# Who splits the queries and keys: batch 0 by VectorE alone, batches 1 to 3 by ScalarE and GpSimd, with rooms of their own

### Which function is being tuned?

```python
h = weight[x]                                   # (4, 512, 192)
z = layernorm(h)                                # eps 1e-5
gx, mw = abs(z).max((0, 1)), abs(qkv_w).max(0)  # over all tokens: one scale per channel
cs = nearest_power_of_2(gx**0.35 / mw**0.65)
qkv = (z / cs) @ (qkv_w * cs).T + qkv_b
a = softmax(q @ k.T * 16**-0.5) @ v             # per head
h = h + a @ proj_w.T + proj_b
out = h + gelu(layernorm(h) @ w1.T + b1) @ w2.T # 192 -> 768 -> 192
```

### What does the change do?

Batch 0: VectorE makes `rest`, middle and lowest. Batches 1 to 3: ScalarE value and middle, GpSimd the rest. `qk32` gets its own room, and `rest` lies in three pieces of `z`. GpSimd makes the identity before the gathers, splits the first maxima ahead of batch 3's tiles, and copies unit 0's v there too. The low parts 5 to 7 of the weights (w1) move to three later places of VectorE's order. ScalarE's `max_rows` and TensorE's `turn_max(0)` come before batch 3's v. Stores and loads of the parts are reordered. Core of the diff:

```diff
-        qk32, rest = borrow(2, 0, QKT, SEQ), borrow(2, QKT * SEQ, QKT, SEQ)
+        qk32 = sb("qk32", [P, QKT, SEQ])
+        rest = [z[:, 0, 0:2, :].rearrange("p t c -> p (t c)"), z[:, 0, 2:4, :].rearrange("p t c -> p (t c)"),
+                z[:, 1, 2:4, :].rearrange("p t c -> p (t c)")]
...
-        BY_POOL = (2, 3)
+        BY_POOL = (1, 2, 3)
... (SyncE)
             load_first_unit()
             store_parts(0)
-            sp.wait_ge(stored[0][0], 16)
-            sp.wait_ge(stored[0][1], 16)
+            wait_stored(0, (0, 1))
             load_unit(0, 1)
             store_parts(1)
+            wait_stored(0, (2,))
+            load_unit(0, 2)
             store_parts(2)
-            sp.wait_ge(stored[0][2], 16)
-            load_unit(0, 2)
+            wait_stored(1, (0, 1))
+            load_unit(1, 0)
             store_parts(3)
...
+            load_unit(1, 1)
+            wait_stored(1, (2,))
+            load_unit(1, 2)
... (GpSimd)
+            gp.memset(ident[:, :], 0.0).then_inc(consts, 1)
...
             gp.wait_ge(ids_in, 16)
...
             gather(0)
-            gp.memset(ident[:, :], 0.0).then_inc(consts, 1)
...
-            for b in range(BATCH):
-                for tile in range(QKT):
-                    if b == BATCH - 1 and tile == QKT - 1:
-                        split_maximum(0)
-                    if b in BY_POOL:
-                        highest(b, tile)
-                        if tile:
-                            lowest(b, tile - 1)
-                    else:
-                        lowest(b, tile)
-                if b in BY_POOL:
-                    lowest(b, QKT - 1)
...
+            for b in BY_POOL:
+                if b == BATCH - 1:
+                    split_maximum(0)
+                    gp.wait_ge(v_taken, TT)
+                    gp.wait_ge(filled, FILLED)
+                    gp.wait_ge(late_in, 16 * 3)
+                    copy_v(0, 0)
+                for tile in range(QKT):
+                    highest(b, tile)
+                    if tile:
+                        lowest(b, tile - 1)
+                lowest(b, QKT - 1)
+            for g in range(1, GROUPS):
                 copy_v(0, g)
... (ScalarE)
+            def first_out():
+                for tile in range(QKT):
+                    act.wait_ge(qk_mm, tile + 1)
+                    value(0, tile, qk32[:, tile, :], qk_taken)
+                    value(0, tile, parts[:, 0, tile, 0, :], hi_first)
+                for t in range(TT):
+                    v_out(0, t)
+
+            def qkv_out(b):
                 for tile in range(QKT):
                     act.wait_ge(qk_mm, QKT * b + tile + 1)
-                    if not first:
-                        act.wait_ge(lo_done, QKT * (b - 1) + tile + 1)
-                    if b >= 2:
+                    if b == 1:
+                        act.wait_ge(lo_first, tile + 1)
+                    else:
+                        act.wait_ge(lo_done, QKT * (b - 2) + tile + 1)
                         act.wait_ge(stored[b % 2][tile], 16 * (b // 2))
...
+                    value(b, tile, qk32[:, tile, :], qk_taken)
+                    if b == 2 and tile == 0:
+                        smooth_hi(3)
+                    if tile:
+                        middle(b, tile - 1)
+                if b == BATCH - 1:
+                    max_rows(0, 0, first=True)
+                v_out(b, 0)
+                middle(b, QKT - 1)
+                for t in range(1, TT):
+                    v_out(b, t)
... (VectorE)
-            REST_OF = {(0, 0): (0,), (0, 1): (1,), (0, 2): (2,), (1, 0): (3,), (2, 0): (4, 5), (2, 1): (6,), (2, 2): (7,)}
+            REST_OF = {(0, 0): (0,), (0, 1): (1,), (0, 2): (2,), (1, 0): (3,), (2, 0): (4,)}
...
+            weight_rest(5)      # before the last two maxima of x
...
+            weight_rest(6)      # while GpSimd raises the maximum to its power
...
             smooth_lo(0)
-            def split(b, tile): ...
+            weight_rest(7)
+
+            def split_first(tile):
+                dve.wait_ge(qk_taken, tile + 1)
+                dve.wait_ge(hi_first, tile + 1)
+                dve.tensor_tensor(rest[tile], qk32[:, tile, :], parts[:, 0, tile, 0, :], ALU.subtract).then_inc(rest_first, 1)
+                dve.wait_ge(rest_first, tile + 1)
+                dve.tensor_copy(parts[:, 0, tile, 1, :], rest[tile]).then_inc(mid_first, 1)
+                dve.wait_ge(mid_first, tile + 1)
+                dve.tensor_tensor(parts[:, 0, tile, 2, :], rest[tile], parts[:, 0, tile, 1, :], ALU.subtract).then_inc(lo_first, 1)
...
+            smooth_lo(1)
+            for tile in range(QKT):
+                split_first(tile)
+            smooth_lo(2)
+            early = early_maxima(early, sum(EARLY[1]) + sum(EARLY[2][0:QKT]))
+            smooth_lo(3)
+            early = early_maxima(early, sum(EARLY[2][QKT:]) + sum(EARLY[3]))
             early_maxima(early, LEAD * TT - early)
... (TensorE)
-            pe.wait_ge(w_lo_done, WJ)
+            pe.wait_ge(w_lo_done, WJ - 3)
...
+                if b == BATCH - 1:
+                    pe.wait_ge(qk_taken, QKT * b + 1)
+                    turn_max(0)
+                if b == 0:
+                    pe.wait_ge(w_lo_done, WJ)
                 for t in range(TT):
...
-                    if b == BATCH - 1 and t == MAX_AFTER:
-                        pe.wait_ge(qk_taken, QKT * b + 1)
-                        turn_max(0)
```

More of the change, by code:

```diff
@@ L195, in decoder_layer @@
         hi_done, rest_done, mid_done, lo_done = (sem(n) for n in ("hi_done", "rest_done", "mid_done", "lo_done"))
+        hi_first, rest_first, mid_first, lo_first = (sem(n) for n in ("hi_first", "rest_first", "mid_first", "lo_first"))
         stored = [[sem(f"stored{i}_{j}") for j in range(QKT)] for i in range(2)]
@@ L244, in decoder_layer @@
         M_DMAS = 16
-        MAX_AFTER = 1
-        BY_POOL = (2, 3)
+        BY_POOL = (1, 2, 3)
         BEFORE_SCORES = 28
@@ L309, in store_parts @@
                 for tile in tiles:
-                    sp.wait_ge(lo_done, QKT * b + tile + 1)
+                    sp.wait_ge(lo_done if b else lo_first, QKT * max(b - 1, 0) + tile + 1)
                     sp.dma_start(qk_parts[b, tile].rearrange("n r s -> r n s"), parts[:, b % 2, tile, :, :]).then_inc(stored[b % 2][tile], 16)
@@ L325, in load_first_unit @@
             def load_first_unit():
-                for part, count in ((0, hi_done), (1, mid_done), (2, lo_done)):
+                for part, count in ((0, hi_first), (1, mid_first), (2, lo_first)):
                     for to, tile, pieces in ((QS[0][0], 0, Q_PART), (KS[0][0], 1, K_PART)):
@@ L333, in load_first_unit, with wait_stored @@
                                              parts[0:UNIT_CH, 0, tile, part, :]).then_inc(qk_in[0][0], 16)
+            def wait_stored(b, tiles):
+                for tile in tiles:
+                    sp.wait_ge(stored[b % 2][tile], 16 * (b // 2 + 1))
             load_first_unit()
             store_parts(0)
-            sp.wait_ge(stored[0][0], 16)
-            sp.wait_ge(stored[0][1], 16)
+            wait_stored(0, (0, 1))
             load_unit(0, 1)
             store_parts(1)
+            wait_stored(0, (2,))
+            load_unit(0, 2)
             store_parts(2)
-            sp.wait_ge(stored[0][2], 16)
-            load_unit(0, 2)
+            wait_stored(1, (0, 1))
+            load_unit(1, 0)
             store_parts(3)
-            for tile in range(QKT):
[L347 to L350, removed]
+            load_unit(1, 1)
+            wait_stored(1, (2,))
+            load_unit(1, 2)
+            for b in (2, 3):
+                wait_stored(b, range(QKT))
             for b in range(2, BATCH):
@@ L366, in _ @@
         def _(gp):
+            gp.memset(ident[:, :], 0.0).then_inc(consts, 1)
+            gp.memset(ident16[:, :], 0.0).then_inc(consts, 1)
+            gp.wait_ge(consts, 2)
+            for m in (ident, ident16):
+                gp.affine_select(out=m[:, :], in_=m[:, :], compare_op=ALU.not_equal, fill=1.0,
+                                 base=0, pattern=[[-1, P]], channel_multiplier=1).then_inc(consts, 1)
             gp.wait_ge(ids_in, 16)
@@ L443, in copy_v, with lowest, highest @@
                     ALU.add).then_inc(vu_ready, 1)
[L445 to L448, removed]
+            def lowest(b, tile):
+                gp.wait_ge(mid_done, QKT * (b - 1) + tile + 1)
+                gp.tensor_tensor(parts[:, b % 2, tile, 2, :], rest[tile], parts[:, b % 2, tile, 1, :],
+                                 ALU.subtract).then_inc(lo_done, 1)
+            def highest(b, tile):
+                gp.wait_ge(qk_taken, QKT * b + tile + 1)
+                gp.tensor_copy(parts[:, b % 2, tile, 0, :], qk32[:, tile, :]).then_inc(hi_done, 1)
+                gp.wait_ge(hi_done, QKT * (b - 1) + tile + 1)
+                gp.tensor_tensor(rest[tile], qk32[:, tile, :], parts[:, b % 2, tile, 0, :],
```

(37 more changed lines are left out.)

### What did one profiled run look like?

How to read it: one execution, slowest core, us unless ns; L and a number is a source line. 1 busy time by engine, 2 the same in 40 slices (tenths; PEclk the granted TensorE clock), 3 DMA queues, 4 the chain that set the end, 5 groups by cost and what they waited for, 6 DMA issues and landing times.

```text
span 301.7 us, 4364 instructions
## 1 busy us (share of the span) xinstructions
PE 262.4 (87%) x1518; PEld 150.9 (50%) x1518; DVE 206.1 (68%) x425; ACT 175.2 (58%) x247; POOL 80.8 (27%) x131
## 2 busy tenths in 40 slices
PE   0344488798699999999999999999998999999995
PEld 0333377565123332333333323333447998999995
DVE  2498679988388988898989898987475442551101
ACT  2447599554666877677677786776654604314130
POOL 5772015899410830201202202121121211020000
PEclk9996579999799999999999999999999999999999
DMA  4623203787655455232240000000000001010101
GB/s 93 166 78 72 74 21 104 225 259 213 200 145 133 124 140 147 59 96 74 54 123 4 0 3 4 0 2 4 0 2 1 0 2 52 2 52 0 52 2 52
DMA packets 17027, 21.36 MB, mean 71 GB/s; under 512 B 5238, under 2 KB 13774, under 8 KB 17006
## 3 DMA queue, kind: packets, MB, share of 16 engines
q1 hardware_dynamic: 16058, 19.37, 22.7%
q0 software_dynamic: 768, 1.57, 2.0%
q10 hardware_dynamic: 180, 0.15, 0.1%
HBM read 13.64 MB, written 6.29 MB: 66 GB/s over the span
## 4 chain that ended last, share of the span: by engine, by line
PE 68%; DVE 9%; ACT 8%; issue 6%; DMA 4%; POOL 4%; POOLq 0%; DVEq 0%; ACTq 0%
PE ps L1017 13%; PE ps L985 12%; PE ps L1006 12%; PE ps L1103 10%; PE ps L1092 9%; PE ps L1081 3%; PE ps L967 2%; PE ps L1064 2%; DMA h<-in_L_tok_weight_dram,ids 2%; DVE negmax L797 2%; PE ps L1032 2%; ACT prob L597 2%; ACT z L521 1%; ACT parts L603 1%; DMA QS<-mrows 1%
## 5 line engine op out<-in xcount | busy, mean ns | idle before, releaser
L797 DVE TENSOR_REDUCE negmax<-ps 128x1 f32<-128x512 f32 x192 | 123.0, 685 | 21.1 <-PE ps L985 20.6
L629 ACT ACTIVATE prob<-ps 128x1024 f32<-128x1024 f32 x96 | 93.0, 1021 | 37.8 <-PE ps L1006 37.8
L1017 PE MATMUL ps<-prob,VU 128*32 128x512 f32 x384 | 51.1, 604 | 0.0
L672 ACT ACTIVATE parts<-ps,b 128x512 f32<-128x512 f32 x24 | 16.5, 689 | 41.3 <-PE ps L1092 41.3
L985 PE MATMUL ps<-KS,QS 112*128 112x512 bf16 x96 | 30.7, 384 | 2.9 <-DVE negmax L797 2.7
L1103 PE MATMUL ps<-w,parts 128*128 128x192 f32 x192 | 32.2, 326 | 0.0
L1103 PEld LDWEIGHTS ps<-w,parts 128*128 128x128 f32 x192 | 31.1, 190 | 0.1
L400 POOL CAST mparts<-negmax 128x16 bf16<-128x16 f32 x12 | 2.4, 198 | 100.4 <-DVE negmax L797 81.8
L985 PE MATMUL ps<-hid_lo,hid_hi 112*128 112x512 bf16 x96 | 28.9, 382 | 0.0
L1006 PE MATMUL ps<-QS,KS 115*128 115x512 bf16 x96 | 26.2, 396 | 2.3 <-DMA QS<-mrows 2.0
L1006 PE MATMUL ps<-hid_hi,hid_lo 115*128 115x512 bf16 x96 | 24.9, 379 | 0.2 <-DMA hid_hi<-mrows 0.2
(11 more groups left out here) (141 smaller groups left out, 429.2 us busy)
## 6 DMA issues: line engine op xcount, KB each, us to landing
qk_parts<-parts SPq DMA_DIRECT2D x12, 384.0 KB, 3.7
hid_hi<-qk_parts SPq DMA_DIRECT2D x42, 64.0 KB, 2.2
hid_lo<-qk_parts SPq DMA_DIRECT2D x42, 64.0 KB, 2.2
QS<-qk_parts SPq DMA_DIRECT2D x35, 64.0 KB, 2.2
KS<-qk_parts SPq DMA_DIRECT2D x35, 64.0 KB, 2.2
out_dram<-h SPq DMA_DIRECT2D x4, 384.0 KB, 2.3
prob<-in_L_ffn_in_weight_dram SPq DMA_DIRECT2D x1, 576.0 KB, 5.9
w<-in_L_ffn_out_weight_dram SPq DMA_DIRECT2D x1, 576.0 KB, 5.1
```

The source lines that it names most:

```text
L629: act.activation(prob[:, kt, 2 * pair:2 * pair + 2, :], ps[:, 2 + 2 * pair:4 + 2 * pair, :], ACT.Exp).then_inc(p_ready, 1)
L672: act.activation(hid32[:, m, :], ps[:, 4 + m % 2, :], ACT.Gelu, bias=b1[:, m:m + 1]).then_inc(gelu_done, 1)
L797: dve.tensor_reduce(negmax[:, bass.ds(unit, 1), t, head].rearrange("p o -> p o"), ps[:, max_bank(TT * head + t, early), :], AX.X, ALU.max, ...
L1017: last = mm(ps[head * TILE_COLS:(head + 1) * TILE_COLS, 6, :], VU[g][:, kt, head, :], prob[:, kt, head, :], start=kt == 0, stop=kt == KT - 1)
```

### What were the times without the change?

| | |
|---|---|
| device time, median of 3 runs | 305.48 us (304.7 to 305.51) |
| the profiled execution's own time | 303.63 us |
| its span | 301.7 us |
| TensorE busy | 262.4 us (87%) |
| VectorE, ScalarE, GpSimd busy | 206.1, 175.2, 80.8 us |
| mean granted TensorE clock | 0.965 |
| lowest parts of batches 0 and 1 on GpSimd | 1.17 to 1.60 us each |
| first exponential of the loop | starts at 79.93 us |
| chain that ended last | PE 68%, DVE 9%, ACT 8%, issue 6%, DMA 4%, POOL 4% |

### Faster or slower?

Run time went up by 2.0%.

The changed kernel took 310.94 us (median of 4 runs, 310.12 to 312.08) against 305.5 us before: on record as 1.0199 times the time, 95% interval 1.0172 to 1.0226 (the two medians alone give 1.0178). It is slower.

A forecast was written before the change was run, and what follows sets the result against it. The prediction took the chain ahead of the attention loop as the bound, with GpSimd alone setting the splitting. Head 1.5 us plus splitting 1.5 us made 3.0 us off 305.5, hence 302.5 us, range 300.7 to 305.0.

The forecast's parts named there:

- GpSimd alone sets this chain: Splitting before the loop: GpSimd's work on batches 1 to 3, 8.9 us a batch from 48.9, runs end to end to 72.5.
- The forecast gain of 3.0 us: Whole kernel: 1.5 us from the head plus 1.5 us from the splitting, off 305.5 us.
- The maximum's rows: End of splitting: ScalarE's rows follow GpSimd's work to 73.8, and their 3.17 us DMA lands at 77.0 instead of 79.0.
- the loop's first exponential: Start of the attention loop: last middle, v copies and table load end near 78.3, exponential about 1.5 us before 79.93.
- The head: Before splitting: three w1 low parts move into later VectorE gaps, normalisation can start at 25.78, not 27.47; 1.5 us counted.
- the loop passes a shift on nearly whole: Attention loop: TensorE is busy 12.00 of 12.00 us, so an earlier start should reach the end nearly whole.
- The rival, subtractions on GpSimd stretched to 1.6 us: Splitting: 18 subtractions longer by 0.4 us beside ScalarE and VectorE add 7 us, giving 309.5 us; slower had chance 0.09.
- the 0.77 on faster: Whole kernel: chance given to a faster result; within 0.3% had 0.14, slower 0.09.

### Why was the prediction wrong?

The measured cause is the order of the engines' queues that came with the new division of work, and not that division by itself. With GpSimd and ScalarE still splitting batches 1 to 3, and the queues' order around batch 3 put back, the kernel took 304.5 us, 0.9983 times the kernel before (0.9962 to 1.0003), where the change as made took 310.94 us (1.0199). The other pieces of the change (head, rooms, the order of stores and loads) stayed in that kernel, so the loss is not theirs. Under the new orders the division does cost: with these kept and batch 1 given back to VectorE the kernel took 308.46 us (1.0109).

About half of the loss is one item: with batch 3's x alone made earlier (ScalarE's high parts ahead of batch 1's last middle part, VectorE's low parts ahead of all row maxima) it took 307.82 us, 1.0083 times; that is 0.0116, or 3.5 us of 305.4 (3.1 us by the medians). VectorE's half of that was not enough: with its low parts made earlier and batch 1's v copies put ahead of the middle parts, but ScalarE's high parts left in their place, the kernel took 311.88 us. The other 0.0100, 3.1 us (3.3 by the medians), went when the maxima's split was put behind two of batch 3's tiles and GpSimd's v copy behind all of them, the maximum's turning and its rows behind two of batch 3's v, and batch 1's v copies ahead of the middle parts. How those 3.1 us divide among these was not measured; with the split and GpSimd's v copy alone put back in the changed kernel it took 309.7 us (1.0147).

Point by point:

- **"GpSimd alone sets this chain" is the step that failed.** The forecast laid GpSimd's operations end to end and put the split of the first 16 row maxima at about 67 to 69, as if the maxima were ready. GpSimd's own work came as forecast: cast 0.61, subtraction 1.16 us (2.93 us a tile, which the forecast added up to 2.95), batch 2 done at 67.0 (forecast 66.7). But the 16th maximum was ready at 74.7, and GpSimd stood 7.8 us; 4.7 us into that wait, at 71.73, batch 3's first value was ready. The arrival of neither was worked out, though the split had been moved to a place where everything behind it waits for it. The 16th maximum's scores stand in TensorE's order behind batch 3's second tile. That tile needs batch 3's x: its low parts VectorE now makes behind six maxima (62.42), its high parts ScalarE makes behind a middle part that waits for GpSimd (57.15). And the first of those maxima came late because TensorE waited 2.1 us for a v copy behind another such middle part. This is a circle of four engines, each in its own order.
- **The forecast gain of 3.0 us did not come with the orders put back either.** 304.5 us is 0.5 us under the kernel before (0.9983 of 305.34), and the interval reaches from 1.2 us less to 0.1 us more. In that kernel's trace GpSimd goes from batch 2 to batch 3 without a gap, yet the rows' DMA is issued at 77.25 us, against 75.80 before and 73.8 in the forecast. Whether some other order lets this division gain is open.
- **The relief of VectorE.** No term was counted for it, rightly: it became idle time (8.6 us from 49.5 to 58.1).
- **The maximum's rows, forecast to land at 77.0 instead of 79.0, and the loop's first exponential, forecast 1.5 us earlier.** The exponential came 8.1 us later, at 88.03 instead of 79.93. The rows of the maximum left ScalarE at 80.93, and behind their DMA the v copies waited 1.4 us; TensorE then waited 2.8 us for one of them and started the first scores at 86.93, without a wait for the DMA. The forecast did list the v copies behind the rows, but as ScalarE's time alone, not as what TensorE's last v and the maxima behind it wait for.
- **The head, forecast at 1.5 us less, gave 0.6 us** in the pair of traces, less than the head differs among kernels with the same head (2.6 us, below). VectorE's shift for batch 2 was ready at 25.65 instead of 27.43, in line with the forecast. But the forecast let the normalisation start at 25.78, which is the end of the first of two w1 copies on ScalarE; the second ended at 26.38, so at most 1.1 us could be won. In the changed kernel these copies ended only at 27.7, because TensorE's transposes ahead of them ran slowly (eight in 1.97 us; before, eight took 1.11 us). The forecast held ScalarE's end fixed.
- **That the loop passes a shift on nearly whole** held in this pair of traces: from the first exponential to the end it is 221.8 us before and 222.0 after.
- **The rival, subtractions on GpSimd stretched to 1.6 us**, did not come: they took 1.15 to 1.50 us, and GpSimd was busy 80.8 us in both kernels. The kernel is slower, but by another way.
- **Chances**: the 0.77 on faster rested on one engine's sum.

### What carries over to other kernels?

When work moves to another engine, follow each queue, not each engine's sum: an operation that waits for the new owner holds up everything behind it in its own queue, also what the new owner needs next. Ahead of any item that is moved forward in a queue, work out when its last input arrives; if that is later than the items it overtakes, they wait with it. The sign to look for in a profile is a stretch in which several engines lose busy time at once, with idle times of some us that name each other.

### What did the runs show of the hardware?

Some of TensorE's waits cost about twice here, since it worked at the lower level of its clock afterwards. In the changed kernel it waited 2.3 us for VectorE until 65.68; the matmuls of batch 3 then started 0.43 us apart, and 0.23 us apart from 72.0 on (timeline of TensorE):

```profile
69.43 0.63 PE L1195 MATMUL ps<-X_hi,qkvT_lo 128*128 128x512 f32 x1
69.85 0.63 PE L1195 MATMUL ps<-X_both,qkvT_hi 128*128 128x512 f32 x1
...
72.00 0.39 PE L1195 MATMUL ps<-X_lo,qkvT_hi 128*128 128x512 f32 x1
72.23 0.40 PE L1195 MATMUL ps<-X_hi,qkvT_lo 128*128 128x512 f32 x1
```

The granted clock was 0.50, the lower of the two levels, from 65.7 to 71.9, and 1.00 from 72 to 75; over the whole stretch from 58 to 79 it was 0.83, where it had been 1.00 before. The Trainium skill, on the page "TensorE: Matmul & The Clock Gate" (Part 1), says that the clock gate has two states, 1.2 and 2.4 GHz; by that, the two spacings of 0.43 and 0.23 us agree, at a ratio of 1.9. From the two spacings, the 6.2 us at the lower level would have taken some 3.3 us at the upper one (an estimate).

The length of the wait alone did not decide it. Behind a wait of 2.13 us for a v copy, which ended at 53.31, the changed kernel's granted clock was 0.50 from 55.1 to 57.9. With batch 3's x made earlier the same wait of 2.13 us ended at 54.16, and the clock stayed at 1.00 up to 74. So part of what that kernel won may be TensorE's clock; this was not separated.

The head's length differs by up to 2.6 us (35.0 to 37.6) among the seven changed kernels, which do the same work up to there, so a gain of 0.6 us in it can't be told from one pair of profiles.
